# Expert rows accumulated by the scatter onto x1 divided by its gate

**Trace summary.** The page is one execution under the profiler, slowest core; times in us unless marked ns, Lnnn a source line. Parts: engine busy times, 40 slices in busy tenths (PEclk is TensorE's granted clock), DMA queues, the critical chain, the costliest instruction groups (busy, mean ns, idle before and its releaser), DMA issues.

```text
span 296.5 us, 6083 instructions
## 1 busy us (share of the span) xinstructions
PE 255.2 (86%) x2153; PEld 119.1 (40%) x2153; DVE 224.5 (76%) x491; ACT 182.6 (62%) x345; POOL 128.5 (43%) x167
## 2 busy tenths in 40 slices
PE   7789879999999999999999999999989796999000
PEld 7253333223323333333323322333327695899000
DVE  4986799999999998999899999999334720445055
ACT  3545728898988797778789778879781310332000
POOL 7305999993029142056024027105057672167500
PEclk9999999999999999999999999999999999999755
DMA  7354234224450332554106247100000004011193
GB/s 205 92 174 149 92 97 147 61 93 149 164 166 21 117 119 74 193 158 154 62 20 185 71 142 207 33 3 0 3 9 21 2 16 113 35 53 42 42 315 110
DMA packets 26213, 28.99 MB, mean 98 GB/s; under 512 B 4993, under 2 KB 19775, under 8 KB 26184
## 3 DMA queue, kind: packets, MB, share of 16 engines
q1 hardware_dynamic: 22344, 24.59, 27.0%
q0 software_dynamic: 1536, 2.05, 2.3%
q10 hardware_dynamic: 2304, 1.97, 2.1%
HBM read 15.12 MB, written 14.52 MB: 100 GB/s over the span
## 4 chain that ended last, share of the span: by engine, by line
PE 40%; DVE 31%; issue 10%; ACT 7%; POOL 5%; DMA 5%; POOLq 1%; ACTq 0%; DVEq 0%; SPq 0%
DVE neg_max L905 16%; PE ps L1403 13%; PE ps L1389 9%; PE ps L1374 5%; POOL choice_rows L607 4%; ACT probs L749 3%; ACT probs L730 2%; PE ps L1329 1%; PE ps L1430 1%; DMA qk<-choice_rows 1%; PE ps L1580 1%; PE ps L1298 1%; PE ps L1443 1%; DMA x_sb<-in_L_attn_x 1%; POOL slot_rows L578 1%
## 5 line engine op out<-in xcount | busy, mean ns | idle before, releaser
L905 DVE TENSOR_REDUCE neg_max<-ps 128x2 f32<-128x1024 f32 x128 | 151.1, 1217 | 7.1 <-PE ps L1374 6.2
L749 ACT ACTIVATE probs<-ps 128x512 f32<-128x512 f32 x232 | 126.7, 596 | 26.1 <-PE ps L1389 23.9
L1389 PE MATMUL ps<-q_op,k_op 56*128 56x512 bf16 x256 | 85.1, 384 | 1.2 <-ACT probs L749 0.9
L1403 PE MATMUL ps<-probs,v_op 128*32 128x256 f32 x1024 | 81.6, 391 | 2.8 <-ACT oT L682 1.4
L1374 PE MATMUL ps<-k_op,q_op 54*128 54x512 bf16 x256 | 69.6, 382 | 1.3 <-ACT mod_row L627 0.5
L578 POOL DMA_INDIRECT slot_rows<-routed,dest x32 | 31.7, 990 | 51.9 <-DVE dest L1079 28.4
L1389 PEld LDWEIGHTS ps<-q_op,k_op 56*128 56x128 bf16 x256 | 21.0, 93 | 60.6 <-ACT probs L749 42.5
L1403 PEld LDWEIGHTS ps<-probs,v_op 128*32 128x32 f32 x1024 | 20.5, 108 | 39.9 <-issue 35.5
L1329 PE MATMUL ps<-ident 128*128 128x128 f32 x210 | 27.3, 286 | 4.4 <-DMA slot_rows<-routed,dest 2.3
L1329 PEld LDWEIGHTS ps<-ident 128*128 128x128 f32 x210 | 24.8, 148 | 5.5 <-issue 2.5
L607 POOL DMA_INDIRECT choice_rows<-qk_rest,back x16 | 15.5, 971 | 17.4 <-DVE slot_w L1222 12.5
(11 more groups left out here) (173 smaller groups left out, 291.3 us busy)
## 6 DMA issues: line engine op xcount, KB each, us to landing
q_op<-q_stack SPq DMA_DIRECT2D x32, 108.0 KB
k_op<-k_stack SPq DMA_DIRECT2D x32, 108.0 KB
choice_rows<-sq SPq DMA_DIRECT2D x4, 512.0 KB, 4.9
q_stack<-qk_part SPq DMA_DIRECT2D x4, 384.0 KB, 2.6
k_stack<-qk_part SPq DMA_DIRECT2D x4, 384.0 KB, 2.7
slot_rows<-xn SPq DMA_DIRECT2D x2, 528.0 KB, 5.0
probs<-slot_rows SPq DMA_DIRECT2D x4, 264.0 KB, 3.6
x_sb<-in_L_attn_x SPq DMA_DIRECT2D x4, 256.0 KB, 4.4
```

The source lines that it names most:

```text
L749: nc.scalar.activation(probs[:, t % 2, h, :], ps[:, key_bank(n)[0], :], ACT.Exp).then_inc(exp_ok, 1)
L905: nc.vector.tensor_reduce(out=neg_max[:, n // PT % 2, n % PT:QT:PT], in_=ps[:, bank:bank + 2, :], axis=AX.X, op=ALU.max, negate=True).then ...
L1389: mm(ps[:, bank, :], k_op[rows, g, h, t * P:(t + 1) * P], q_op[rows, g, h, :], start=True, stop=True).then_inc(key_mm, 1)
L1403: last = mm(ps[32 * h:32 * h + 32, PV_BANK, cols], v_op[:, g, t, h, :], probs[:, t % 2, h, cols], start=(t == 0 and u % 2 == 0 and piece = ...
```

**Timings so far.**

| what | before |
|---|---|
| median of 3 runs | 298.15 us |
| the profiled execution | 298.19 us, span 296.5 us, mean granted clock 0.969 |
| TensorE busy | 255.2 us (86%) |
| VectorE busy | 224.5 us (76%) |
| ScalarE busy | 182.6 us (62%) |
| GpSimd busy | 128.5 us (43%) |
| chain that ended last, by engine | PE 40%; DVE 31%; issue 10%; ACT 7%; POOL 5%; DMA 5% |

**Task.**

```
mod = (silu(c) @ wmod)                       # sa, ca, ga, sb, cb, gb
ga, gb = sign(.) * max(abs(.), 0.25)         # gates kept away from zero
h  = layernorm(x) * (1 + ca) + sa
x1 = x + ga * attention(h) @ Wo              # 16 heads of 8, scores with a variance term
h  = layernorm(x1) * (1 + cb) + sb
for each of 2 experts of 8 that a token picks (top 2 of the router, 256 slots an expert):
    y = ((h @ W[e]) * silu(h @ V[e])) @ W_out[e] * probability
out = x1 + gb * (sum of the token's two y)
```

**Patch.** The first-choice half of `choice_rows` is filled with x1 divided by the gate instead of zeros; the zero fill shrinks to the second half. For that VectorE takes the reciprocal of the gates once, and multiplies x1 by it, in the last batch of the loop and, for the last batch, behind the slot numbers. The scatters back add onto what lies there (`compute_op`). The last addition of the sums, that of x1, goes. The index bounds of the scatters are put into registers once. The slots are read in eight pieces, one for each expert, and slot weights are worked out by expert. The last two experts' down products are handed on chunk by chunk, the second chunk in another bank.

```diff
-    PIECES = 4
+    PIECES = 8
...
+        SPLIT_DOWN = NE - 2
+        def down_count(d, k):
+            return d + 1 if d < SPLIT_DOWN else SPLIT_DOWN + (d - SPLIT_DOWN) * CC + k + 1
+        def down_bank(d, k):
+            return 6 + d % 2 if d < SPLIT_DOWN or k == 0 else d % 2
...
-                        elif b == 1:
-                            sp.dma_start(zero_v[g], zeros).then_inc(s_zero, 16)
+                        elif b == 1 and g < NCLEAR // 2:
+                            sp.dma_start(zero_v[NCLEAR // 2 + g], zeros).then_inc(s_fill, 16)
...
+            for b in range(B):
+                sp.wait_ge(ratio_ok, b + 1)
+                sp.dma_start(choice_v[:, 0, b, :, :], x_sb[:, b * TB:(b + 1) * TB, :]).then_inc(s_fill, 16)
...
+            def held(name, value):
+                reg = nc.gpsimd.alloc_register(name)
+                nc.gpsimd.reg_mov(reg, value)
+                return nc.gpsimd.snap(reg)
...
-                            bounds_check=SLOTS - 1, oob_is_err=False).then_inc(s_scat[b % 2], 16)
+                            bounds_check=last_slot, oob_is_err=False).then_inc(s_scat[b % 2], 16)
...
+            last_slot, last_choice = held("last_slot", SLOTS - 1), held("last_choice", 2 * N - 1)
...
-            pool.wait_ge(s_zero, 16 * NCLEAR)
+            pool.wait_ge(s_fill, 16 * (NCLEAR // 2 + B))
             for e in range(NE):
                 pool.wait_ge(slotw_ok, e // EP + 1)
-                pool.wait_ge(dn_ok, e + 1)
                 for k in range(e * CC, (e + 1) * CC):
+                    pool.wait_ge(dn_ok, down_count(e, k - e * CC))
                     nc.gpsimd.indirect_dma_start(
                         out=choice_rows, out_offset=bass.IndirectOffsetOnAxis(ap=back[:, k:k + 1], axis=0),
-                        in_=y_sb[:, k, :], in_offset=None, bounds_check=2 * N - 1, oob_is_err=False).then_inc(s_back, 16)
+                        in_=y_sb[:, k, :], in_offset=None, bounds_check=last_choice, oob_is_err=False, compute_op=ALU.add
+                    ).then_inc(s_back, 16)
...
+                if b == B - 1:
+                    if now == (2, 1, 2):
+                        gate_inverse()
+                    elif now == (2, 2, 1):
+                        ratio(0)
+                    elif now == (2, 2, 3):
+                        ratio(1)
+                    elif now == (3, 2, 2):
+                        ratio(2)
...
+            def gate_inverse():
+                dve.wait_ge(gates_ok, 1)
+                nc.vector.reciprocal(gate_rec[:, :, :], mod_row[:, :, 3, :]).then_inc(grec_ok, 1)
+            def ratio(b):
+                x1 = x_sb[:, b * TB:(b + 1) * TB, :]
+                dve.wait_ge(grec_ok, 1)
+                dve.wait_ge(xn2_act, b + 1 if b < B - 1 else B + 1)
+                nc.vector.tensor_tensor(x1, x1, gate_rec[:, b:b + 1, :].broadcast_to([P, TB, E]), ALU.mult
+                                        ).then_inc(ratio_ok, 1)
...
+            ratio(B - 1)
...
-                    dve.wait_ge(dn_mm, e)
                     dve.wait_ge(slotw_ok, d // EP + 1)
-                    cs = slice(d * CC, (d + 1) * CC)
-                    nc.vector.tensor_tensor(y_sb[:, cs, :], ps[:, 6 + d % 2, 0:CC * E].rearrange("p (k e) -> p k e", e=E),
-                                            slot_w[:, cs, None].broadcast_to([P, CC, E]), ALU.mult).then_inc(dn_ok, 1)
+                    for k0, k1 in ((0, CC),) if d < SPLIT_DOWN else ((k, k + 1) for k in range(CC)):
+                        dve.wait_ge(dn_mm, down_count(d, k0))
+                        cs = slice(d * CC + k0, d * CC + k1)
+                        nc.vector.tensor_tensor(y_sb[:, cs, :], ps[:, down_bank(d, k0), k0 * E:k1 * E
+                                                                   ].rearrange("p (k e) -> p k e", e=E),
+                                                slot_w[:, cs, None].broadcast_to([P, k1 - k0, E]), ALU.mult).then_inc(dn_ok, 1)
 
             def combine(b):
...
-                dve.wait_ge(ysum_ok, 2 * b + 1)
-                nc.vector.tensor_tensor(y, y, mod_row[:, b, 3:4, :].broadcast_to([P, TB, E]), ALU.mult).then_inc(ysum_ok, 1)
-                dve.wait_ge(ysum_ok, 2 * b + 2)
-                nc.vector.tensor_tensor(y, y, x_sb[:, tiles, :], ALU.add).then_inc(fin_ok[b], TB)
+                dve.wait_ge(ysum_ok, b + 1)
+                nc.vector.tensor_tensor(y, y, mod_row[:, b, 3:4, :].broadcast_to([P, TB, E]), ALU.mult).then_inc(fin_ok, 1)
```

More of the change, by code:

```diff
@@ L200, in adaln_moe_program @@
         xT = hT_room[:, 0:2 * CAP].rearrange("p (i s) -> p i s", i=2)
+        gate_rec = sb("gate_rec", [P, B, E])
         second = sb("second", [P, SC])
@@ L234, in adaln_moe_program @@
         s_wqk = [sem(f"s_w{n}") for n in "qk"]
-        s_clear, s_zero = sem("s_clear"), sem("s_zero")
+        s_clear, s_fill = sem("s_clear"), sem("s_fill")
         ot_half, out_half = sem("ot_half"), sem("out_half")
@@ L243, in adaln_moe_program @@
         s_y = [sem(f"s_y{b}") for b in range(B)]
-        s_out = [sem(f"s_out{b}") for b in range(B)]
+        s_out = sem("s_out")
         dve_step, pool_step = sem("dve_step"), sem("pool_step")
@@ L281, in adaln_moe_program @@
         second_ok, wpart_ok, slotw_ok = (sem(n) for n in ("second_ok", "wpart_ok", "slotw_ok"))
-        ysum_ok = sem("ysum_ok")
-        fin_ok = [sem(f"fin_ok{b}") for b in range(B)]
+        ysum_ok, grec_ok, ratio_ok = (sem(n) for n in ("ysum_ok", "grec_ok", "ratio_ok"))
+        fin_ok = sem("fin_ok")
         def chain(eng, s, base=0):
@@ L321, in store_out @@
         def store_out(eng, b):
-            eng.wait_ge(fin_ok[b], TB)
-            eng.dma_start(out_v[:, b * TB:(b + 1) * TB, :], ysum[:, b, :, :]).then_inc(s_out[b], 16)
+            eng.wait_ge(fin_ok, b + 1)
+            eng.dma_start(out_v[:, b * TB:(b + 1) * TB, :], ysum[:, b, :, :]).then_inc(s_out, 16)
         block = ctx.enter_context(nc.Block())
@@ L436, in _ @@
                 store_out(sp, b)
-            for b in range(B):
-                sp.wait_ge(s_out[b], 16)
+            sp.wait_ge(s_out, 16 * B)
         @block.gpsimd
@@ L1568, in slots, with rise, down @@
                 last.then_inc(slot_t, 1)
+            def rise(e, w, bank, done):
+                for f in range(FC):
+                    last = mm(ps[:, bank + e % 2, f * CAP:(f + 1) * CAP], w[:, e, f * P:(f + 1) * P], xT[:, e % 2, :],
+                              start=True, stop=True)
+                last.then_inc(done, 1)
+            def down(d):
+                pe.wait_ge(hid_ok, d + 1)
+                if d >= 2:
+                    pe.wait_ge(dn_ok, d - 1)
+                for k in range(CC):
+                    if d >= SPLIT_DOWN and k > 0:
+                        pe.wait_ge(slot_ok, d + 1)
+                    for f in range(FC):
+                        last = mm(ps[:, down_bank(d, k), k * E:(k + 1) * E], hid[:, d % 2, f, k * P:(k + 1) * P],
+                                  dn_sb[:, d, f, :], start=(f == 0), stop=(f == FC - 1))
+                    if d >= SPLIT_DOWN or k == CC - 1:
+                        last.then_inc(dn_mm, 1)
             slots(0)
@@ L1577, in _ @@
                         pe.wait_ge(hid_ok, e - 1)
[L1578 to L1582, removed]
-                if e >= 1:
[L1584 to L1592, removed]
+                    rise(e, gt_sb, 4, gate_mm)
+                    rise(e, up_sb, 2, up_mm)
+                if e >= 1:
+                    down(e - 1)
 _INS = ["L0_attn_x", "L0_attn_Wq", "L0_attn_Wk", "L0_attn_Wv", "L0_attn_Wo", "L0_ffn_router_w", "L0_ffn_router_b",
```

**Outcome.** The edit cost 2.4% of the run time.

The changed kernel takes 306.35 us (median of 4 runs, 304.59 to 308.62) against 298.21 us before: a ratio of 1.0245, 95% interval 1.017 to 1.0319. It is slower, where a small gain was forecast; the interval leaves open whether by more or less than 2%. The profiled execution took 304.59 us with a span of 302.8 us, 6.3 us more than the span before. Single runs of one kernel differ by a few us, the longer ones of this kernel at a lower granted clock (0.945 to 0.952 against 0.962), so sums by stage are taken from the traces.

The account below looks back on a forecast made before the run. The prediction took a serial tail behind the attention loop as the bound, TensorE and GpSimd sharing the experts' pace, GpSimd alone binding the last scatters. Terms: -3.1 - 0.5 - 0.6 - 0.3 + 1.4 + 0.5 = -2.6 us, giving 295.5 us, range 292 to 299.5.

Parts of the forecast that it names:

- The price of the addition: At the scatters back: an accumulating scatter reads before it writes, so only its landing was priced, at +0.5 us.
- a dearer scatter as the way to a slower kernel: Scatters back: building costs GpSimd more, 1.9 us apart, adding some 9 us, about 304 us; slower by over 2%: chance 0.10.
- The landing: After a scatter back: the 2.25 us until its data lands should grow by 0.5 us.
- Deleting the third operation of each batch: Sums on VectorE: four additions of x1, 0.69 us each, plus their wait go, about -3.1 us.
- The reciprocal in the loop: VectorE, behind the last row maxima: some 3.2 us, holding TensorE's logits from 209.90 until about 211.3, +1.4 us.
- Bounds in registers: Register work leaves the start of scatter runs: -0.5 us at slot scatters, -0.6 us at scatters back, split downs included.
- Eight pieces: Slots read in eight pieces let the first expert start perhaps 0.3 us sooner, an estimate.

**Why the prediction was wrong.**

The forecast was 295.5 us, 2.6 us less than before; measured were 306.35 us, 8.1 more. The main cause: a scatter that adds takes GpSimd 1.55 us where one that writes takes 0.97. With 0.30 us between them they start every 1.85 us instead of 1.28, two for each expert of 2.84 us, so GpSimd becomes the pace of the expert stage, and sixteen scatters cover 27.8 us instead of 20.6. That is +7.2 us on the path, and the landing of the last, counted from its start, adds another 1.0 us. With the scatters of the changed kernel writing again (which leaves x1 out of a token's sum) it took 297.08 us, a ratio of 0.9931 to the kernel before; with the addition put alone into the kernel before, that took 308.16 us, a ratio of 1.0334. What is dearer is GpSimd's own work, not the moving of the rows: with the index bound at 0, so that all rows but one were dropped, 0.02 MB moved instead of 0.87 and a scatter still took 1.546 us. The queue carries 144 packets for an adding scatter of 128 rows where a writing one has 32; whether their number sets the scatter's time isn't shown.

Point by point:

- The price of the addition. This is the step that failed: the sum priced it only where data lands, and left the scatters back at 0.97 us of work, 1.28 us apart, with no term for GpSimd's own time. They came at 1.55 us and 1.85 apart. The prediction did name a dearer scatter as the way to a slower kernel, at 1.9 us apart and about 304 us, which is nearly what came, but gave a kernel slower by over 2% a chance of only 0.10. No row of the kernel before had an adding scatter to price it by. The trace of the kernel before shows how little room there was: two scatters took 2.55 us of an expert's 2.84, so a growth of some 0.14 us each was all that could hide.
- The landing was to grow by 0.5 us, as the scatter reads before it writes: it grew by 1.02, from 2.25 to 3.27 us. Of that, 0.58 us is again the scatter's own longer time on GpSimd; from its end to the landing the growth was 0.44 us. The Trainium skill, DMA: Bandwidth & Descriptors, section "Rules for kernel authors", says that an accumulating DMA reads its destination and writes it later. The trace fits that: with almost nothing moved the landing was 2.71 us, 0.56 shorter. How much of it is the reading isn't shown.
- Deleting the third operation of each batch was to bring 3.1 us: the sums went from 8.58 to 5.79 us, 2.79. The rest is a wait of 0.27 us for the load of a later batch, which the shorter sums now reach too soon.
- The reciprocal in the loop was to cost 1.4 us: it took 3.34 us (3.2 were forecast), TensorE's logits started 1.43 us later, and the last slot scatter 1.35. With the reciprocal moved behind the operation that TensorE waits for, that wait was gone and the stretch 1.3 us shorter. This step was right.
- Bounds in registers were to bring 0.5 us at the slot scatters and, with the last two experts' down products split, 0.6 at the scatters back. Almost none of it came. From the end of VectorE's last operation to the first slot scatter it was 0.89 us before (235.80 to 236.69) and 0.80 after (237.26 to 238.06), so the 0.49 us listed as issue was in the main no work that a held bound removes. Scatters back that write cover 20.54 us with all other parts of the change in place, against 20.61 before: the chunks of the last two experts are ready earlier, but GpSimd is still at earlier scatters then.
- Eight pieces were to bring 0.3 us, an estimate without a row behind it: from the last slot scatter to the first gate product it was 0.43 us less. The size came near, but no run changes the pieces alone. What ends last there is now no longer the load but 22 transposes of the identity that only keep TensorE busy: they run for 2.59 us behind the landing, to 251.93 us.

Without the landing's term the forecast's other terms make -3.1 us. The change without its addition measured a ratio of 0.9931 (0.9889 to 0.9974), some 2 us less than before, and 1.6 us by the profiled spans (294.9 against 296.5); the gain of the registers and the split that didn't come is 1.1 us. So the rest of the sum held roughly, and the addition turned the sign. In the traces the whole change moved the span by 6.3 us, the medians by 8.1; in which stage the runs without a trace lost the rest isn't shown.

**What to carry to other kernels.**

A change that takes an addition away from one engine gives it to another: price the changed transfer on the engine that issues it, not only on the path of the data, and compare it with the room that engine has. Here 0.58 us more a scatter on an engine with 0.14 us to spare cost 8.2 us with the landing, and saved 2.8. An instruction put into an engine's idle time is free only if nothing that a third engine waits for stands behind it: the same 3.3 us reciprocal cost 1.3 us more ahead of such an operation than behind it.

**What the runs showed of the hardware.**

- An indirect scatter of 128 rows of 512 bytes takes GpSimd 0.97 us when it writes and 1.55 us when it adds, and makes 32 and 144 packets. The adding one is as long, and makes as many packets, when nearly all of its rows are out of bounds.
- From the end of the last scatter to its landing it took 1.28 us when it wrote and 1.72 us when it added.
- Scatters back to back start 0.30 us after the one before ends, with the bound as a constant or in a register.
- A reciprocal of 128x512 in float32 takes VectorE 3.34 us, a product of the same shape 0.69.
